# Four convolution taps moved to the vector engine, bilinear rows to GpSimd, and slots written out in a fused eight-image kernel

**Trace summary.** One profiled execution on the slowest core, in us unless ns is written; L12 is line 12 of the kernel. 1 busy time (PEld: TensorE's weight loads), 2 busy tenths in 40 slices (PEclk: granted clock), 3 DMA queues, 4 the chain that ended last, 5 costly groups with the idle time before them and its releaser, 6 DMA issues.

```text
span 2688.4 us, 36469 instructions
## 1 busy us (share of the span) xinstructions
PE 2231.1 (83%) x10521; PEld 1302.9 (48%) x10521; DVE 1263.0 (47%) x3232; ACT 1318.3 (49%) x1710; POOL 704.0 (26%) x841
## 2 busy tenths in 40 slices
PE   8985789988998889888998899888998898555454
PEld 3355534444554446444654446444654456444443
DVE  0064333266436553555355552655355644676443
ACT  5540134455555655555565554655555544433433
POOL 0000011233223322323232232322232323333332
PEclk9995688999999998999898888988898988777777
DMA  6611044699989999899999988997798887677898
GB/s 256 262 74 51 32 157 187 255 356 343 357 336 347 349 345 366 329 346 345 354 357 351 351 333 333 355 360 316 316 358 342 339 341 285 279 294 290 321 335 322
DMA packets 109815, 808.00 MB, mean 301 GB/s; under 512 B 10881, under 2 KB 10881, under 8 KB 11393
## 3 DMA queue, kind: packets, MB, share of 16 engines
q1 hardware_dynamic: 109696, 806.59, 78.6%
HBM read 538.12 MB, written 268.44 MB: 300 GB/s over the span
## 4 chain that ended last, share of the span: by engine, by line
PE 40%; DMA 26%; issue 16%; DVE 9%; DVEq 3%; SPq 2%; POOL 2%; POOLq 1%; ACT 1%; ACTq 1%
DMA out<-xres 24%; PE ps L623 21%; PE ps L816 10%; DVE xres L1174 4%; PE ps L634 4%; DVEq L1178 2%; PE ps L775 2%; DMA xres<-x 1%; DVE prod L844 1%; PE ps L766 1%; SPq L380 1%; POOL interp L470 1%; DVE odds L857 1%; PE ps L739 1%; POOLq L462 1%
## 5 line engine op out<-in xcount | busy, mean ns | idle before, releaser
L623 PE MATMUL ps<-xin,taps 128*64 128x512 f32 (+1 forms) x4608 | 1164.1, 656 | 11.3 <-DMA xin<-x 11.3
L1174 DVE SCALAR_TENSOR_TENSOR xres<-ps,scale,xres 128x1024 f32<-128x1024 f32 (+2 forms) x768 | 675.0, 924 | 351.6 <-PE ps L816 204.7
L816 PE MATMUL ps<-interp,pairs 128*128 128x256 f32 (+1 forms) x2304 | 572.4, 411 | 164.1 <-DVE xres L1174 103.3
L623 PEld LDWEIGHTS ps<-xin,taps 128*64 128x64 f32 x4608 | 342.1, 143 | 670.4 <-issue 665.7
L470 POOL TENSOR_TENSOR interp<-cst 128x2048 f32<-128x2048 f32 x128 | 462.4, 3613 | 714.7 <-PE ps L816 712.5
L560 ACT ACTIVATE xres<-xres,shift 128x2048 f32<-128x2048 f32 x256 | 505.1, 1998 | 281.6 <-DMA xres<-x 281.2
L816 PEld LDWEIGHTS ps<-interp,pairs 128*128 128x128 f32 x2304 | 477.8, 221 | 244.9 <-issue 164.3
L565 ACT ACTIVATE junk<-xin 128x2048 bf16<-128x2048 f32 x256 | 487.9, 1906 | 25.6 <-issue 18.3
L441 POOL TENSOR_TENSOR coef<-mu,ivar 128x16 f32<-128x16 f32 x80 | 17.8, 223 | 979.3 <-DVEq L862 979.3
L549 ACT ACTIVATE resp<-logp 128x32 f32<-128x32 f32 x160 | 28.0, 222 | 416.1 <-DVEq L1047 416.1
L775 PE MATMUL ps<-resp,feat 128*128 128x16 f32 x640 | 96.1, 284 | 119.8 <-DVEq L1056 119.6
(11 more groups left out here) (168 smaller groups left out, 1287.2 us busy)
## 6 DMA issues: line engine op xcount, KB each, us to landing
xin<-x SPq DMA_DIRECT2D x128, 2048.0 KB, 10.3
xres<-x SPq DMA_DIRECT2D x256, 1024.0 KB, 6.6
out<-xres SPq DMA_DIRECT2D x256, 1024.0 KB, 10.4
cst<-consts SPq DMA_DIRECT2D x1, 412.0 KB, 3.0
wg<-w_guide SPq DMA_DIRECT2D x1, 256.0 KB, 12.2
wgx<-w_guide_x SPq DMA_DIRECT2D x1, 256.0 KB, 11.5
wf<-w_fuse SPq DMA_DIRECT2D x1, 256.0 KB, 11.2
wd<-w_down SPq DMA_DIRECT2D x1, 18.0 KB, 3.1
```

The source lines that it names most:

```text
L623: mm = pe.matmul(half[:, :, 1:] if kx == 0 else half, taps[:, 2 * t + i, n, :], tap_input(h, i, ky, kx), start=n == 0, stop=n == len(TAPS) ...
L816: mm = pe.matmul(ps[:, PS_UP + pos // 4, (pos % 4) * W:(pos % 4 + n) * W], pairs[:, m, :], interp[:, pos:pos + n, :].rearrange("c r w -> c ...
L1174: m = dve.scalar_tensor_tensor(dst, up[:, pos * W:(pos + r1 - r0) * W], sc, dst, ALU.mult, ALU.add)
```

**Starting point.**

| what | value |
|---|---|
| median of 3 runs | 2708.01 us (2685.93 to 2717.92) |
| span of the profiled execution | 2688.4 us |
| PE busy | 2231.1 us (83%) |
| DVE busy | 1263.0 us (47%) |
| ACT busy | 1318.3 us (49%) |
| POOL busy | 704.0 us (26%) |
| moved by DMA | 808.00 MB, mean 301 GB/s |

**Task.**

```python
x = conv(sx, w_down, stride 2, pad 1, groups=c2)       # 3x3, two channels in, one out
labels = kmeans(normalised x[0], K)                     # on image 0 alone
v5 = einsum('bchw,ck->bkhw', x, soh / scnt)             # mean of each cluster's channels
mu, var = gmm_fit(v5)                                   # per image, 10 EM iterations
y = sigmoid(einsum('bkn,kn->bk', box(mu, var), w_conv))
pre_up = y[:, slabel][..., None, None] * x + x
sx = bilinear_up_x2(repeat(pre_up, 2, axis=1) * w_up) + sx
# layer 1
y = relu6(bn(w_fuse @ relu6(w_guide @ mean(sx))))
out = sx + y[:, :, None, None]
```

**Modification.** The program is one unrolled list of slots in place of loops. Per convolution step PE makes five taps (ten products), DVE makes four taps into `acc`, and PE adds `acc` with two more products by a selection matrix. Bilinear rows are blended on GpSimd, and the columns are eight products of the transposed rows with one constant matrix. In image 0 the products for k-means are summed, on raw values less a pivot, beside the convolution; normalising is done on the sums. Four further steps are convolved between the k-means iterations. Input loads are issued by ACT, which also copies the halo row. There are three residual buffers, five when the input buffers are no longer needed.

```diff
+RING = S * 2
+LEAD = 2 * RING
+DVE_TAPS = ((1, 1), (1, 2), (2, 1), (2, 2))
+PE_TAPS = ((0, 1), (0, 2), (1, 0), (2, 0), (0, 0))
...
-        xin = sb("xin", [P, 2, 2, XR + 1, W])
-        xres = sb("xres", [P, 2, 2, XR, W])
-        interp = sb("interp", [P, XR, W])
...
+        conv = sb("conv", [P, TILES, RING * CN])
+        xin = sb("xin", [P, TILES, 2, XR + 1, W])
+        xres = sb("xres", [P, 3, 2, XR, W])
+        acc = sb("acc", [P, TILES, 2, CN])
+        rdiff = sb("rdiff", [P, CR + 1, WC])
+        rows = sb("rows", [P, CR, 2, WC])
...
+        KM_STEPS = 4
+        FREE = LEAD - STEPS - KM_STEPS
+        def conv_steps(n):
+            if n >= 0:
+                return range(n + LEAD, min(n + LEAD, LAST - 1) + 1)
+            k = n + STEPS
+            first = STEPS + KM_STEPS
+            return range(first + FREE * k // STEPS, first + FREE * (k + 1) // STEPS)
...
+        TAIL = LAST - LEAD
+        res_of, res_use = [], []
+        for o in range(LAST):
+            r = o % 3 if o < TAIL + 2 else (3, 4, *((TAIL + 2 + d) % 3 for d in range(3)))[(o - TAIL - 2) % 5]
+            res_of.append(r)
+            res_use.append(res_of.count(r))
+        def residual(o, i):
+            r = res_of[o]
+            return xres[:, r, i, :, :] if r < 3 else xin[:, r - 3, i, 1:XR + 1, :]
...
-                    pool.tensor_tensor(
-                        interp[:, :, :],
-                        cst[:, ds(C_COEF + XR * (2 * u + h), XR)].unsqueeze(2).to_broadcast([P, XR, W]),
-                        cst[:, C_U:C_U + W].unsqueeze(1).to_broadcast([P, XR, W]),
-                        ALU.mult).then_inc(interp_ready, 1)
...
+            def row_blend(o):
+                b, s, t = place(o)
+                own = conv_strip(o).rearrange("c (r w) -> c r w", w=WC)
+                pool.tensor_tensor(rdiff[:, 0, :], own[:, 0, :], above[:, t, :], ALU.subtract)
+                pool.tensor_tensor(rdiff[:, 1:CR, :], own[:, 1:CR, :], own[:, 0:CR - 1, :], ALU.subtract)
...
+                at = C_COEF + XR * s
+                for par in range(2):
+                    pool.tensor_tensor(rows[:, :, par, :], rdiff[:, par:par + CR, :],
+                                       cst[:, at + par:at + XR:2].unsqueeze(2).to_broadcast([P, CR, WC]),
+                                       ALU.mult)
+                pool.drain()
+                pool.tensor_tensor(rows[:, :, :, :], rows[:, :, :, :],
+                                   own.unsqueeze(2).to_broadcast([P, CR, 2, WC]), ALU.add)
+                pool.drain().then_inc(rows_ready, 1)
...
+            def next_input(g):
...
+                if g + 2 < LAST:
+                    act.wait_ge(halo, g + 1)
+                    load(g + 2)
...
+            def add_dve_taps(g):
+                b, s, t = place(g)
+                pe.wait_ge(acc_ready, split_count(g) + 1)
+                for i in range(2):
+                    mm = pe.matmul(half(g, i), cst[:, C_SEL:C_SEL + G],
+                                   acc[:, t, i, :].rearrange("c (r w) -> c r w", w=WC), start=False, stop=True)
...
+            def first_image():
+                for g in range(STEPS):
+                    s, t = g // 2, g % 2
+                    q = 4 * (s - 1) + 2 * t
+                    if s >= 1:
+                        turn(q)
+                        turn(q + 1)
+                    conv_taps(g, PE_TAPS, 0, len(PE_TAPS))
+                    if s >= 1:
+                        gram_product(q)
+                        gram_product(q + 1)
+                    add_dve_taps(g)
...
+            def early_taps(done, count):
+                for p in range(done, min(done + count, KM_STEPS * len(ALL_TAPS))):
+                    n = p % len(ALL_TAPS)
+                    conv_taps(STEPS + p // len(ALL_TAPS), ALL_TAPS, n, n + 1)
+                return done + count
...
+            def widen(o):
+                if o == 0:
+                    pe.wait_ge(conv_done, LEAD)
+                for h in range(2):
+                    pe.wait_ge(tc[h], o + 1)
+                    if o >= 1:
+                        pe.wait_ge(up_taken[h], o)
+                    for m in range(4 * h, 4 * h + 4):
+                        mm = pe.matmul(ps[:, PS_UP + m // 2, (m % 2) * 2 * W:(m % 2 + 1) * 2 * W], pairs[:, m, :],
+                                       cst[:, C_U:C_U + 2 * W], start=True, stop=True)
+                    mm.then_inc(up_ps[h], 1)
...
+                if n >= 0:
+                    turn_rows(n)
+                if fits and k == 1:
+                    mixture_mean(b)
+                if len(steps):
+                    conv_taps(steps[0], PE_TAPS, 0, 4)
+                if iterates:
+                    block_sums(EM_ITERS * b + k - 2)
+                if len(steps):
+                    conv_taps(steps[0], PE_TAPS, 4, 5)
+                if iterates:
+                    mixture_sums(EM_ITERS * b + k - 2)
+                if fits:
+                    rest_of_mixture(b, k)
+                if n >= 0:
+                    widen(n)
+                for g in steps:
+                    if g != steps[0]:
+                        conv_taps(g, PE_TAPS, 0, 5)
+                    add_dve_taps(g)
+                if fits and k >= 2 and k % 2 == 0 and b + 1 < B:
+                    next_means(b, k)
...
+            def dve_taps(g, lo, hi):
...
+                for n in range(lo, hi):
+                    ky, kx = DVE_TAPS[n]
+                    k = 3 * ky + kx
+                    for i in range(2):
+                        dst = acc[:, t, i, :].rearrange("c (r w) -> c r w", w=WC)
+                        w_ = wd[:, 2 * t + i, k:k + 1]
+                        if n == 0:
+                            dve.tensor_scalar(dst, tap_input(t, i, ky, kx), w_, None, ALU.mult)
+                        else:
+                            dve.scalar_tensor_tensor(dst, tap_input(t, i, ky, kx), w_, dst, ALU.mult, ALU.add)
+                    d = dve.drain()
+                if hi == len(DVE_TAPS):
+                    d.then_inc(acc_ready, 1)
...
+                if iterates:
+                    em_expect(e)
...
+                if len(steps):
+                    dve_taps(steps[0], 0, 1)
+                if iterates:
+                    em_resps(e)
+                if len(steps):
+                    dve_taps(steps[0], 1, 3)
+                if iterates:
+                    em_parts(e)
+                if len(steps):
+                    dve_taps(steps[0], 3, 4)
+                for g in steps[1:]:
+                    dve_taps(g, 0, 4)
+                if iterates:
+                    em_update(e)
...
+                if n >= 0:
+                    output(n)
...
```

More of the change, by code:

```diff
@@ L97, in shape_constants @@
         u[x1[w], w] += fx[w]
-    c[:, C_U:C_U + W] = np.concatenate([u, u])
+    c[:WC, C_U:C_U + W] = u
+    c[WC:, C_U + W:C_U + 2 * W] = u
     y0, _, fy = coords(HC, H)
     for y in range(H):
[L102 to L110, removed]
+        near = y // 2
+        if y0[y] == near:
+            assert y % 2 == 1 or fy[y] == 0
+            c[:, C_COEF + y] = fy[y]
+        else:
+            assert y0[y] == near - 1 and y % 2 == 0
+            c[:, C_COEF + y] = fy[y] - np.float32(1)
     for k, ch in enumerate(np.round(np.linspace(0.0, TILES * P - 1.0, K)).astype(np.int64)):
@@ L287, in runs @@
[L287 to L301, removed]
@@ L306, in build, with place @@
[L306 to L317, removed]
+        def place(step):
+            return step // STEPS, step // 2 % S, step % 2
@@ L409, in _, with load_residual, store @@
-            stage_body(B + 1, False, True, more_out=False)
-            for h in range(2):
-                for i in range(2):
-                    sp.wait_ge(stored[h][i], 16 * B * STEPS // 2)
+            def load_residual(o, i):
+                b, s, t = place(o)
+                sp.dma_start(residual(o, i).rearrange("c r w -> c (r w)"), xv[b, t, :, i, s, :]) \
+                    .then_inc(xres_in[res_of[o]][i], 16)
+            def store(o, i):
+                b, s, t = place(o)
+                sp.wait_ge(result[i], o + 1)
+                sp.dma_start(ov[b, t, :, i, s, :], residual(o, i).rearrange("c r w -> c (r w)")) \
+                    .then_inc(stored[res_of[o]][i], 16)
@@ new lines, in _ @@
+            sp.wait_ge(em_stat, 1)
+            for o in range(3):
+                for i in range(2):
+                    load_residual(o, i)
+            ahead = 3
+            for n in range(LAST):
+                for i in range(2):
+                    store(n, i)
+                if n == TAIL - 1:
+                    sp.wait_ge(conv_done, LAST)
+                    sp.wait_ge(halo, LAST)
+                if n >= 1:
+                    news = 3 if n == TAIL - 1 else 1
+                    for o in range(ahead, min(ahead + news, LAST)):
+                        for i in range(2):
+                            r = res_of[o]
+                            if res_use[o] > 1:
```

(257 more changed lines are left out.)

700 lines of the change are left out of this document (208 added, 492 removed).

**Estimate beforehand.** In the steady stages PE and DMA were taken to share the limit; after the change, DVE and DMA nearly level. Sum: 2708 - 45 (slots) - 30 (early stages) - 25 (tail), about 2608 us; forecast 2610, range 2470 to 2750.

**Outcome.** The kernel now needs 1.8% more time.

The changed kernel takes 2750.29 us (median of 4 runs, 2749.09 to 2754.49) against 2709.76 us for the kernel before in the same comparison: a ratio of 1.0175, 95% interval 1.0122 to 1.0228. It is slower. The kernel before is unsteady from run to run (2661.80 to 2723.18 us over all 30 runs on record), so each ratio in this document is taken to its fast runs of the same comparison; all four runs of the changed kernel lie above that whole range.

A forecast was written before the change was run, and what follows sets the result against it.

The forecast's parts named there:

- The step that failed: In the slots, GpSimd's work, 3.6 us before and perhaps 6 after, was to stay hidden.
- DVE's own work: In iterating slots, 7 us mixture with drains, 6 taps, 5 output: 17.5 to 19 us; 17.7 on average, about 45 gained.
- The tap products taken off PE: Per slot, 12 of 18 tap products remain on PE, removing about 3 us of 9.
- The transfers: In steady stages, traffic stays; DMA engines at 0.98 instead of 0.93 would allow about 17.3 us per slot.
- The way to the slower side: Taps, mixture, output queue on DVE; iterating slot over 20 us, steady stages up about 120, 2770 total; slower by over 1%: 0.20.
- The early stages: Gram products under the first image and four slots' taps inside k-means iterations give back about 30 us of 210.
- The tail: Last 32 slots, 438 us: five residual buffers bring DMA nearer to full, about 25 us less.

**Why the prediction was wrong.**

The forecast was 2610 us and faster; the kernel takes 2750.29 us and is slower by 1.75%.

**The main cause is that GpSimd's row blend holds DVE.** In an iterating slot (one output step that also iterates the mixture) of 21.7 us, 3.1 us are DVE instructions drawn out beyond their own length while GpSimd blends rows: an operation on nine elements, 0.17 us alone, took 2.31 us and ended within 0.02 us of the blend instruction beside it. With the blend made in the first slot alone, which leaves out the interpolated image from the second slot on and keeps DVE's work, the kernel took 2486.97 us, 263 us less and 7% faster than the kernel before. With GpSimd filling a tile in its place, which reads nothing (5.5 us per slot for the blend's 6.6), it took 2605.70 us, 119 us over the kernel without the blend: most of the cost goes with GpSimd's reading. With the blend kept whole but begun while DVE writes the output, it took 2673.08 us.

**The step that failed** was the sentence that GpSimd's work, 3.6 us before and perhaps 6 after, stays hidden: a term put at nothing. Its size was about right (6.6 us) and no engine waited for its result. What was missed is that it takes DVE's time without ever being waited for. The old interpolation weights did not show this, since they were made while DVE wrote its output, and those instructions, one operand in PSUM and one in SBUF, keep their length (1.28 us) beside GpSimd. But the trace before held a small sign of it: the mixture's product `prod` had a mean of 819 ns there, 693 ns without GpSimd work, and it was long (up to 1.05 us) only where a GpSimd copy was in progress when it started.

**DVE's own work** was sized well. The forecast had 17.5 to 19 us for an iterating slot. Measured without stalls are 5.4 us of mixture, 5.4 of taps and 5.1 of output, plus drains, and 18.95 us with the blend gone. Averaged with the shorter slots, 17.7 us per slot was forecast; with the blend gone an image of 16 slots took 276 us, or 17.3 us per slot; as changed it took 313 us, or 19.6 us per slot. The six images of 96 slots were to gain 45 us and lost 122 in the traces, so this term is off by 167 us, more than the whole miss of 140. The tap products taken off PE were sized right, 3.3 us per slot for a forecast 3, though they were 10.1 us before (557.9 us in 55 slots) and not 9.

**The transfers** were forecast to allow 17.3 us per slot at a share of 0.98. With the blend gone the slots ran at 17.3 us, at a share of 0.92 to 0.94, which moved 362 to 374 GB/s where 0.93 moved 347 before; so the share is no straight measure of what the transfers allow. As changed it was 0.82: the transfers did not set the time.

**The way to the slower side** had been named in part: taps, mixture and output in order on DVE, slots of over 20 us, 2770 us in all. The outcome is close to that price (the six images grew by 122 us for a priced 120), but by luck: taps, mixture and output in order came to 18.95 us without the blend, so what lifts the slot over 20 us is the blend. With all nine taps back on PE, and the blend kept, the kernel took 2707.34 us, 43 us less, and its iterating slots still took 21.3 us: DVE then waited 4.4 us per slot for mixture sums queued behind PE's tap products.

**The early stages** gained 52 us up to the first output, where 30 were forecast. **The tail**, the last two images, gained 21 us where 25 were forecast, and 10 us were lost again after the last output. The 21 us are a sum of two terms: the last image gained 66 us, with five residual buffers, whose part in it was not tested apart; the image before it lost 45, since the column products had moved behind the mixture's sums in PE's order and 6.2 us of them stood before each output. That order change had not been seen. With it undone the image took 217.2 us in place of 264.3 and the kernel 2707.27 us.

**What to carry to other kernels.**

Work given to an idle GpSimd was not free to DVE here though nobody waited for its result: look in the trace for DVE instructions of a few elements that take a microsecond, and compare their ends with those of GpSimd's instructions. Place GpSimd's work beside DVE instructions that kept their length here, those with one operand in PSUM and one in SBUF or the TENSOR_REDUCE, as far as it fits: begun beside the output it won 77 us of the 263. Giving the blend to another engine was not tried. And where one engine is relieved in a chain that alternates between engines, look at the order in its queue: taking 5.4 us of taps off DVE here moved the wait to PE.

**What the runs showed of the hardware.**

What is held depends on both sides. Beside GpSimd instructions that read SBUF, DVE instructions with two operands in SBUF were held (means of 590 ns for `ldiff`, alone 170) and so were TENSOR_SCALAR ones (first tap 929 ns, alone 484). Beside GpSimd fills that only write, those with two operands ran at their own length and TENSOR_SCALAR alone was held (first tap 1023 ns, alone 484). TENSOR_REDUCE (0.69 us for `odds`) and the output (1.28 us) kept their length in both. A held instruction did not always end with GpSimd's: of the 284 in the changed kernel's trace that ran over 0.2 us past their own length, all ran beside a GpSimd instruction and 226 ended within 0.3 us of the end of one.

The Trainium skill says this in "SBUF — State Buffer", section "Who interferes with whom": VectorE and GpSimd share a pair of ports under an exclusive lock; a two-port mode, which `tensor_scalar` can enter, contends with GpSimd, and two SBUF inputs only with a GpSimd instruction that reads. This case's runs agree, by the numbers above. Of the two-port mode the same section says that whoever issues first holds the pair for the whole instruction and the other blocks. The trace shows the like for an instruction with two SBUF inputs: `ldiff` started 0.05 us after the blend instruction and ended 0.02 us after it.
